# Embedding remainders added in halves, and gathers placed between two GpSimd subtractions

### Which function is being tuned?

```python
e = jnp.stack([tbl_0[ids[:, 0]], ..., tbl_31[ids[:, 31]]], axis=1)      # [1024, 32, 64]
def _cin_layer(h, h0, W, b):
    Wr = W.reshape(W.shape[0], h.shape[1], h0.shape[1])
    x = jnp.einsum('bhd,bmd,ohm->bod', h, h0, Wr) + b[None, :, None]
    return jax.nn.relu(x)
x1 = _cin_layer(e, e, W1, b1)                  # W1: 128 x (32*32)
x2 = _cin_layer(x1[:, :64], e, W2, b2)         # W2: 128 x (64*32)
z = jnp.sum(jnp.concatenate([x1[:, 64:], x2], axis=1), axis=-1)
h = jnp.concatenate([z, dense_ctx], axis=1)
h = jnp.maximum(h @ W_top1 + b_top1, 0.0)
h = jnp.maximum(h @ W_top2 + b_top2, 0.0)
y = h @ W_top3
```

### What does the change do?

`add_negative` works on one half of the fields instead of all 32, so that there are twice as many accumulating DMAs, of 512 KB each; the first remainder is added in steps 9 and 10 (before: all of it in step 9), the second in steps 12 and 13 (before: in step 11), and ScalarE's negations and copies of parts follow in other steps. In every step the gathers stand between the third subtraction of GpSimd's order (X) and the fourth (Y), where they stood behind Y and the DMA of E. The gathers per step change: step 7 has one instead of two, step 11 two instead of one.

```diff
-SHARES = (2, 2, 2, 2, 2, 2, 2, 2, 2, 1, 2, 1, 3, 2, 3, 2)
+SHARES = (2, 2, 2, 2, 2, 2, 2, 1, 2, 1, 2, 2, 3, 2, 3, 2)
...
-NEG1_AT, ADD1_AT, NEG2_AT, ADD2_AT = (8, 9), 9, 11, 11
-PARTS_AT = {10: ((0, 0),), 12: ((1, 0),), 13: ((2, 0), (0, 1)), 14: ((1, 1),), 15: ((2, 1),),
+NEG1_AT, ADD1_AT, NEG2_AT, ADD2_AT = (8, 9), (9, 10), (11, 12), (12, 13)
+PARTS_AT = {10: ((0, 0),), 12: ((0, 1),), 13: ((1, 0),), 14: ((2, 0),), 15: ((1, 1), (2, 1)),
...
-            def add_negative(neg, done):
-                nc.gpsimd.dma_start(emb[:, :, :].rearrange("p f d -> p (f d)"), neg[:, :, :].rearrange("p f d -> p (f d)"),
+            def add_negative(neg, half, done):
+                f = slice(half * HALF_F, (half + 1) * HALF_F)
+                nc.gpsimd.dma_start(emb[:, f, :].rearrange("p f d -> p (f d)"), neg[:, f, :].rearrange("p f d -> p (f d)"),
                                     accum_op=ALU.add).then_inc(done, 16)
...
                 rest_by_dma(c, A)
-                if now and g == ADD1_AT:
-                    pool.wait_ge(s_neg1, (t + 2) * 2)
-                if now and g == ADD2_AT:
-                    pool.wait_ge(s_neg2, (t + 2) * 2)
+                if now and g in ADD1_AT:
+                    pool.wait_ge(s_neg1, (t + 1) * 2 + ADD1_AT.index(g) + 1)
+                if now and g in ADD2_AT:
+                    pool.wait_ge(s_neg2, (t + 1) * 2 + ADD2_AT.index(g) + 1)
...
                 rest_by_pool(c, B)
-                if now and g == ADD1_AT:
-                    add_negative(neg1, s_add1)
-                if now and g == ADD2_AT or c == 0:
-                    add_negative(neg2, s_add2)
+                if now and g in ADD1_AT:
+                    add_negative(neg1, ADD1_AT.index(g), s_add1[ADD1_AT.index(g)])
+                if now and g in ADD2_AT:
+                    add_negative(neg2, ADD2_AT.index(g), s_add2)
...
                 rest_by_pool(c, Z)
                 if now and later and g == MOVE_AT:
                     pool.wait_ge(s_emb, (t + 1) * 16)
                 rest_by_pool(c, X)
-                rest_by_pool(c, Y)
-                rest_by_dma(c, E)
                 if now and (g < MOVE_AT or later):
                     before = sum(SHARES[MOVE_AT:g]) if g >= MOVE_AT else FIRST_SHARE + sum(SHARES[:g])
                     for f in range(before, before + SHARES[g]):
                         gather(f)
+                rest_by_pool(c, Y)
+                rest_by_dma(c, E)
...
-                if g == NEG2_AT:
-                    for half in range(2):
-                        negate(act, neg2, t + 1, s_neg2, s_add1, half)
+                if g in NEG2_AT:
+                    negate(act, neg2, t + 1, s_neg2, s_add1, NEG2_AT.index(g))
```

More of the change, by code:

```diff
@@ L202, in dlrm_tower @@
         s_neg2 = sem("s_neg2")
-        s_add1 = sem("s_add1")
+        s_add1 = [sem(f"s_add1{half}") for half in range(2)]
         s_add2 = sem("s_add2")
@@ L331, in iteration @@
                 rest_by_pool(c, B)
-                if now and g == ADD1_AT:
-                    add_negative(neg1, s_add1)
-                if now and g == ADD2_AT or c == 0:
-                    add_negative(neg2, s_add2)
+                if now and g in ADD1_AT:
+                    add_negative(neg1, ADD1_AT.index(g), s_add1[ADD1_AT.index(g)])
+                if now and g in ADD2_AT:
+                    add_negative(neg2, ADD2_AT.index(g), s_add2)
+                if c == 0:
+                    for half in range(2):
+                        add_negative(neg2, half, s_add2)
                 rest_by_pool(c, Z)
@@ L355, in _ @@
             pool.wait_ge(s_neg1, 2)
-            add_negative(neg1, s_add1)
+            for half in range(2):
+                add_negative(neg1, half, s_add1[half])
             for f in range(8, FIRST_SHARE):
@@ L531, in negate @@
         def negate(act, out, t, done, ready, half):
-            act.wait_ge(ready, t * 16 + (16 if ready is s_add1 else 0))
+            if ready is s_add1:
+                act.wait_ge(s_add1[half], t * 16 + 16)
+            else:
+                act.wait_ge(ready, t * 16)
             f = slice(half * HALF_F, (half + 1) * HALF_F)
@@ L545, in copy_parts @@
                 if k == 2:
-                    act.wait_ge(s_add2, t * 16 + 16)
+                    act.wait_ge(s_add2, t * 32 + 32)
                     copy_part(k, q).then_inc(s_parts, 1)
```

### Where does the old version spend its time?

The page is one execution under the profiler, slowest core; times in us unless marked ns, Lnnn a source line. Parts: engine busy times, 40 slices in busy tenths (PEclk is TensorE's granted clock), DMA queues, the critical chain, the costliest instruction groups (busy, mean ns, idle before and its releaser), DMA issues.

```text
span 2317.4 us, 24806 instructions
## 1 busy us (share of the span) xinstructions
PE 2159.7 (93%) x8300; PEld 1439.8 (62%) x8300; DVE 1884.2 (81%) x1952; ACT 1583.7 (68%) x1816; POOL 1859.0 (80%) x1052
## 2 busy tenths in 40 slices
PE   0899999999999899999999999999999989999999
PEld 0466666666666566666666666666666656666665
DVE  2787789878989789987788778987899878888881
ACT  1676677766767677767676667776777766766763
POOL 7797888977988788888787778887889877667672
PEclk9899999999999999999999999999999999999999
DMA  3667867777767777777676677776877776666762
GB/s 80 161 164 168 187 152 167 163 178 170 163 153 170 177 177 169 164 174 179 153 167 148 159 170 171 161 171 166 190 168 164 163 176 161 160 150 145 167 158 48
DMA packets 133680, 372.85 MB, mean 161 GB/s; under 512 B 26737, under 2 KB 27505, under 8 KB 130610
## 3 DMA queue, kind: packets, MB, share of 16 engines
q0 software_dynamic: 47360, 226.53, 48.9%
q1 hardware_dynamic: 86194, 144.75, 20.0%
HBM read 11.51 MB, written 0.00 MB: 5 GB/s over the span
## 4 chain that ended last, share of the span: by engine, by line
PE 71%; DMA 9%; DVE 6%; SPq 5%; POOL 4%; issue 3%; ACT 3%; ACTq 0%; POOLq 0%; DVEq 0%
PE misc L410 16%; PE acc L420 15%; PE acc L419 15%; PE acc L427 14%; PE ybank L405 4%; PE acc L466 4%; DMA yrot<-ysame 4%; POOL low L318 2%; SPq L265 2%; DVE raw L643 2%; SPq L266 2%; DMA xr<-xr 2%; DMA emb<-land 1%; POOL emb L294 1%; DMA land<-in_tbl,idxs 1%
## 5 line engine op out<-in xcount | busy, mean ns | idle before, releaser
L318 POOL TENSOR_TENSOR low<-raw,high 128x1024 fp32r<-128x1024 f32 (+1 forms) x512 | 1403.0, 3001 | 60.3 <-ACT high L561 50.8
L643 DVE TENSOR_TENSOR raw<-ybank,xr 128x1024 f32<-128x1024 f32 (+1 forms) x512 | 680.6, 1350 | 40.3 <-DMA xr<-xr 35.9
L561 ACT CAST high<-raw 128x1024 fp32r<-128x1024 f32 (+1 forms) x512 | 570.4, 1149 | 73.4 <-DVE raw L643 65.6
L643 DVE TENSOR_TENSOR sums<-ybank,xr 128x1536 f32<-128x1536 f32 x256 | 448.8, 1753 | 76.5 <-ACT xr L566 46.0
L410 PE MATMUL misc<-whole,w1t 128*128 128x512 f32 x1024 | 500.8, 612 | 0.0
L419 PE MATMUL acc<-high,w2h 128*128 128x512 f32 x1152 | 458.2, 398 | 31.9 <-ACT high L561 31.9
L312 POOL DMA_DIRECT2D minus<-sums x256 | 268.6, 1049 | 259.2 <-PE acc L420 233.4
L420 PE MATMUL acc<-high,w2l 128*128 128x512 f32 x1152 | 459.1, 398 | 0.0
L559 ACT ACTIVATE minus<-sums 128x1536 fp32r<-128x1536 f32 x256 | 380.9, 1488 | 7.5 <-PE acc L427 1.3
L566 ACT ACTIVATE xr<-misc 64x512 f32<-64x512 f32 x256 | 151.5, 592 | 340.5 <-PE misc L410 337.2
L427 PE MATMUL acc<-low,w2h 128*128 128x512 f32 x1152 | 378.7, 419 | 0.0
(11 more groups left out here) (77 smaller groups left out, 1894.2 us busy)
## 6 DMA issues: line engine op xcount, KB each, us to landing
minus<-sums POOLq DMA_DIRECT2D x256, 768.0 KB, 6.2
yrot<-ysame SPq DMA_DIRECT2D x128, 224.0 KB, 2.6
xr<-xr SPq DMA_DIRECT2D x128, 224.0 KB
xr<-xr SPq DMA_DIRECT2D x128, 192.0 KB
xr<-xr SPq DMA_DIRECT2D x128, 160.0 KB, 2.4
emb<-neg POOLq DMA_DIRECT2D x16, 1024.0 KB, 6.9
xr<-xr SPq DMA_DIRECT2D x128, 96.0 KB, 2.4
xr<-xr SPq DMA_DIRECT2D x128, 64.0 KB
```

The costliest lines, as they stand in the source:

```text
L318: nc.gpsimd.tensor_tensor(rest_of(k), product_of(k), round_of(k).bitcast(F32), ALU.subtract)\
L561: nc.scalar.copy(round_of(k), product_of(k)).then_inc(s_round[k], 1)
L643: nc.vector.tensor_tensor(product_of(k), y, x, ALU.mult).then_inc(s_product[k], 1)
```

### How long did it take before?

| what | value |
|---|---|
| TensorE (PE) busy | 2159.7 us, 93% of the span |
| VectorE (DVE) / ScalarE (ACT) / GpSimd (POOL) busy | 81% / 68% / 80% |
| DMA queue of GpSimd (q0): 226.53 MB | 48.9% of 16 engines |
| DMA queue of the rotations (q1): 144.75 MB | 20.0% of 16 engines |
| issue of a gather (L294), mean, and idle before it | 1029 ns, 0.30 us |
| accumulating DMA of A or E (`minus<-sums`), 768 KB, issue to landing | 6.2 us |
| accumulating DMA of the embedding remainder (`emb<-neg`), 1 MB, issue to landing | 6.9 us |
| bulk copies `emb<-land`, 7, first and last issue | 211.1 and 1869.2 us |
| starts of ScalarE's `xr` (L566) of one tile's steps 9 to 14 | 1045.48, 1063.49, 1080.62, 1096.79, 1120.98, 1137.15 us |

### What did the forecast say?

TensorE, busy 93% of the span, was taken to bound the kernel. Per tile -3 - 6 + 1 + 2 = -6 us, over seven tiles -42 us, gave 2268 us, range 2225 to 2315.

### Did it help?

The kernel now needs 3.0% less time.

The changed kernel took 2244.47 us (median; 2234.96 to 2246.94) against 2315.6 us for the kernel before, measured beside it: a ratio of 0.9697, 95% interval 0.9653 to 0.9741. It is faster by 3.0%. The profiled execution took 2234.96 us, the fastest of its runs, so the trace shows a little more gain than the median.

A forecast was written before the change was run, and what follows sets the result against it.

The forecast's parts named there:

- Step 8: ScalarE's 8.05 us wait for the bulk copy: copy starts some 3 us sooner, worth about 3 of 4.6 us per tile.
- One gather fewer in step 7: Step 7 issues one gather instead of two: about 1.4 us earlier, besides 3.6 us from the gathers' new place.
- The remainder: Step 12's turn of y behind GpSimd's accumulating DMA: halves and later DMA take back 6 of 8 us, less 1.
- Steps with three gathers: Later accumulating DMA closes up on the next; these steps, above all step 12, should lose 1 to 2 us.
- The way to the other side: Two accumulating DMAs overlap every step, delaying VectorE's first product 0.8 us: +102 us against -60, 2353 us; slower by over 1%: 0.13.

### Why the time and its range were right, and where the reasons were wrong

The forecast was 2268 us, 2225 to 2315, faster; measured were 2244.5. The forecast gain was 42 us and the measured one 71. Two causes make it, each shown by taking it alone; they do not add up.

**Main cause, the halves.** With the remainders halved and moved to their new steps, and the gathers left as they were, the kernel took 2259.6 us against 2316.2 (ratio 0.974), 56.6 us less; the two steps that began right behind a 1 MB accumulating DMA fell from 18.9 us each to 16.2 and 16.3. The chain is this: while 1 MB from GpSimd is under way, SyncE's DMA issues take up to 1.7 us instead of 0.6 (25 of 96 took over 1.2 us in those two steps of six tiles, 3 with halves); the rotations come late; VectorE's product waits 1.2 to 3.1 us for them, TensorE for VectorE (54.2 us in all before, 20.2 with the halves). With both halves issued back to back, the slow issues (16) and the long steps (17.9 and 17.5 us) came back, though not all of the loss.

**Second cause, the start of the bulk copy.** With the gathers moved ahead of the fourth subtraction and nothing else changed the kernel took 2267.6 us (ratio 0.977), 48.6 us less, and step 8 fell from 22.2 us to 17.1. Group E's accumulating DMA (768 KB) delays the copy in two ways. A gather issued behind it had landed 5.0 to 6.9 us after its issue with one gather in step 7, and the copy waits for that; with the gathers ahead of it the copy started 2.7 to 3.0 us after the issue of the last one. The Trainium skill, on the page "DMA: Bandwidth & Descriptors", section "Two DMAs through the same engine are not ordered", says that within one queue of an engine descriptors start in order. This trace agrees (5.80 us of GpSimd's idle time behind E's DMA, none when the gathers went ahead of it), though it does not tell a late start of the gather from a slower run. The other way is the copy itself: issued behind E's DMA, on another queue, it needed longer. With the gathers just ahead of E's DMA it could start 1.4 to 3.9 us sooner, but 1.4 to 2.5 us behind E's DMA; it needed 5.9 to 10.2 us instead of 4.5, and step 8 stayed at 22.2 us. With step 7 left without a gather, at the old place, step 8 took 16.2 us in the four of tiles 1 to 6 in which the copy was issued together with E's DMA, and 20.7 and 20.1 us in the two in which it came behind.

Taken alone the two are worth 105 us, together 71. On top of the halves and the new shares, which took 2257.4 us, the new place of the gathers brought only 12.9 us more: by the traces it gave 39.3 us in step 8 and took back 14.1 in steps 9 to 14 and 6.4 in step 0 (the rest lies in steps with no remainder and no copy, where long steps come and go). So the halves carry most of the 71 us. The halves with no gather in step 7 and the gathers at their old place took 2219.4 us, less than the changed kernel in every one of four runs: step 8 was short in most tiles, and neither loss was there.

Point by point:

- **Step 8, forecast 3 us per tile, measured 5.8** (22.2 to 16.4). The mechanism was right: copy earlier, ScalarE's wait shorter. The size was off twice. I counted the 3.6 us by which the gathers are *issued* sooner, and not that they also leave E's DMA behind them in the queue: in tile 3 the copy started 23.3 us after step 7 began instead of 29.3. And I took the disturbance to be 4.6 us per tile, which is TensorE's wait alone; step 8 was 6.0 us over a plain one, and step 9 after it 1.5, with a granted clock of 0.84 to 0.90 in step 9 of tiles 3 and 4. The sum had no term for the clock.
- **One gather fewer in step 7, forecast 1.4 us sooner: nothing by itself.** With halves and new shares but the old place, step 8 stayed at 22.1 us; a single gather behind E's DMA lands about as late as two. With the new place, the shares and the halves together made 17.1 into 16.4 us; how much of that is the shares was not taken apart.
- **The remainder, forecast 6 us back less 1: measured 4.7 net of all losses there** (32.8 us in steps 9 to 14 over seven tiles), 6.7 with the halves alone (46.6 us over seven). The size was right by luck: I read the 8 us from one step of 24.2 us, the longest of the whole trace, and in the mean of six tiles step 12 lost only 2.7 us; step 10, behind the first remainder, which I did not count, lost as much again. The reason had two parts, and the weight lay on the wrong one: I had the gathers push E's DMA behind the turn of y (the two DMAs on SyncE's queue that fill `yrot`). With that alone (gathers just ahead of E's DMA) steps 10 and 12 stayed at 18.7 and 17.9 us, and with the gathers at their new place and whole remainders at 19.1 and 18.3. The slower queue, which I named beside it, is the one that costs.
- **Steps with three gathers, forecast 1 to 2 us lost: measured 2.1 per tile**, as steps 12 to 14 of the changed kernel take 15.0 us more over seven tiles than with the gathers at the old place. It was not step 12, which I named above all (16.4 us against 16.3), but 13 and 14 (17.0 and 17.5 against 16.2 and 16.3). They show where the later DMA of E, three gathers and a half meet. Step 14 of tile 3 in the changed kernel, SyncE's queue and VectorE:

```profile
1095.19 1.29 SPq L266 DMA_DIRECT2D xr<-xr  x1
1096.53 1.38 SPq L265 DMA_DIRECT2D xr<-xr  x1
...
1093.39 1.76 DVE L650 TENSOR_TENSOR sums<-ybank,xr 128x1536 f32<-128x1536 f32 x1 [1.13 <-DMA minus<-sums]
...
1097.32 1.76 DVE L650 TENSOR_TENSOR sums<-ybank,xr 128x1536 f32<-128x1536 f32 x1 [1.44 <-DMA minus<-sums]
```

- **The way to the other side, 0.8 us lost in every step (+102 us): the wait came, the loss did not.** VectorE now waits 153.1 us in 143 waits, 1.07 us each, for the landing of an accumulating DMA (23.0 us before). But a plain step still takes 16.2 us: in the whole kernel before, VectorE had idled for ScalarE instead (87.7 us for `acc` and 58.4 for `ysame`, now 39.2 and 25.0), so it mostly waits for something else. Only where less slack is left does it show: in step 0 (+1.1 us, which the run with the gathers just ahead of E's DMA shows too) and in steps 13 and 14.
- **Not foreseen:** about 16 of the 83 us by which the trace is shorter, in steps that add no remainder and have no bulk copy. Single steps of 18 to 23 us come and go there in nearly every kernel: one issue of SyncE's queue takes 1.7 to 2.3 us, the turn of y falls behind E's DMA, and VectorE waits for it. The last tile, whose work is the same in both, had two such steps before (21.5 and 21.7 us) and one after (18.3). What makes that issue long stays open, and so does whether a later DMA of E guards against it: the kernels with it had 917.7 to 921.5 us in steps 1 to 7 and 15 of tiles 0 to 6, those without it 912.6 to 929.9.

So the sum came out near, with one term too small (step 8), one right by luck and with the wrong carrier (the remainder), and none for the clock.

### What carries over to other kernels?

Put a transfer that others wait for ahead of a large one in the same queue, not behind it: here one gather behind E's DMA cost as much as two (step 8 at 22.1 and 22.2 us), and gathers ahead of it cost little (16.4). Look also at what a transfer on another queue is issued behind, since the bulk copy lost there what its earlier start had gained. Two changes that each gain alone need not add up (105 us taken alone, 71 together): compare the whole with its parts. Look at the duration of each DMA issue beside the landing times; a burst on one queue shows up as slow issues on another, and spreading the burst over two steps can cure it where moving other work does not. A wait that grows sevenfold in the trace, as VectorE's did here, need not cost: plain steps stayed at 16.2 us, and only steps with less slack grew.

### What did the runs show of the hardware that was not expected?

An issue on SyncE's queue, 0.6 us as a rule, took over 1.2 us, up to 1.7, in 25 of 96 cases in the two steps behind a 1 MB accumulating DMA of GpSimd's queue, and in 16 of 96 behind two of 512 KB back to back; with 512 KB at a time it was 3 of 96, but 10 of 48 in step 14 of the changed kernel. The Trainium skill, on the page "DMA: Bandwidth & Descriptors", section "Issuing engines are not separate DMA queues", says that DMAs started by different engines interleave on the same 16 DMA engines, and calls the sequencer's time to initiate one usually small relative to the DMA itself. Here that time is where the contention became visible. By which mechanism the queue holds up the issuing engine, no run shows.

How long the bulk copy of 1 MB on SyncE's queue took, from its issue to ScalarE's first use, went by its order against an accumulating DMA of 768 KB on GpSimd's queue. In the eight traces (56 copies) it took 4.4 to 5.7 us in the 43 cases in which no such DMA had been issued between 0.1 and 4 us ahead of it, also when one followed 0.5 to 0.8 us later, and 5.9 to 10.5 us in the 13 cases in which one had been issued 0.18 to 2.5 us ahead. This is read across the traces; no run was made for it alone.
